# Placing the edges: the class one-hots' second layout, compared on VectorE or copied by ScalarE

## The chip, the cores and the metric

The kernel runs on one core of a Trainium2 chip. A core has five engines with an instruction stream each: TensorE (PE: matmuls, and PEld, the loading of their weights), VectorE (DVE), ScalarE (ACT), GpSimd (POOL) and SyncE (SP, which here issues DMAs). They wait for each other by semaphores. Matmuls write PSUM; the other operands lie in SBUF, 128 partitions wide. The metric is the device time of one execution in microseconds (us); the profile shows one profiled execution.

## The reference

Four layers of a graph network on 6250 nodes with 64 features and 206250 directed edges (`src`, `dst`), sorted by `dst`; behind each layer the node features are added and layer-normalised:

```python
edge_index = jnp.stack([src, dst])
x = _layernorm(x + _L0_gnn_ref(x, edge_index, ...))               # hypergraph convolution, twice segment_sum
x = _layernorm(x + _L1_gnn_ref(x, edge_attr_64, ..., src, dst))   # MLP on [edge, x[dst], x[src]], segment_sum by dst
x = _layernorm(x + _L2_gnn_ref(x, edge_index, ...))               # sigmoid(k[dst] + q[src]) * v[src], segment_sum by dst
x = _layernorm(x + _L3_gnn_ref(x, edge_index))                    # segment_sum of x[src], scaled by degrees
```

All four need the edges grouped, so that gathers and segment sums become matmuls with one-hot matrices.

## The kernel before

Nodes are dealt into NB = 49 blocks of 128. The first stage of interest, `place_edges`, gives every edge a slot. It works in 49 windows, one for each block of `dst`; a window holds 128 partitions x WT = 36 edges, and an edge's class is the block of its `src`. A slot is (window, class, rank among the edges of that class), with 128 slots to a window and class.

For a window w the stage does, by engine:

- VectorE, `match_classes` (L1825): one-hots `ohx` of the class, laid out class by class, 49 x 36 (the 36 edges of a class side by side), in two buffers.
- TensorE, `count_before` (L930, L934): how many edges of a class stand ahead of an edge within its column, and totals of the columns, into PSUM.
- ScalarE, `keep_totals` (L1326, L1327): the totals to SBUF. `repeat_pay` (L1318): three bf16 values of each edge (class + 1, and the two numbers that are to be put into slots), each four times side by side, into `pay4`.
- TensorE, `add_tiles_before` (L943): the totals of earlier columns are added. ScalarE, `keep_before` (L1335, L1337): the counts to SBUF.
- A round later, VectorE, `spread_classes` (L1851): the same one-hots again, but laid out edge by edge, 36 x 52 (49 classes and three that match nothing), into the one buffer `spread`, by comparing the repeated class with a row of numbers. `pick_before` (L1834): the counts times `ohx`; TensorE, `ranks_of` (L952), sums them over the classes; ScalarE, `keep_rank` (L1344, L1345).
- Another round later, VectorE, `match_slots` (L1841): one-hots of the rank, 36 x 128.
- VectorE, `weigh` (L1862, two instructions): `spread` times each of the two numbers, 36 x 52 each, into `wpay`.
- TensorE, `fill_slots` (L962): 36 matmuls of rank one-hots by `wpay`, which put the numbers into slots. ScalarE, `keep_slots` (L1354, L1355); TensorE, `rows_of` (L970); ScalarE, `keep_rows` (L1360).

The order on each engine is written out by hand, in a function `body` for each engine that runs once a window, with work of the window itself and of one to three windows before it. VectorE's: match_classes(w), spread_classes(w-1), pick_before(w-1), match_slots(w-2), weigh(w-1). ScalarE's: keep_totals(w), repeat_pay(w), keep_rows(w-3), keep_before(w), keep_rank(w-1), keep_slots(w-2). TensorE's: count_before(w), rows_of(w-3), add_tiles_before(w), ranks_of(w-1), fill_slots(w-2). Engines meet through semaphores that count windows (`oh_made`, `tots_kept`, `pay4_made`, `spread_made`, `pay_made` and so on). Behind every seventh window VectorE also runs `put_rows` (L1874 to L1878), which works out the row in memory that each edge's features go to.

Meanwhile GpSimd fetches the edges' features and scatters them to those rows by indirect DMAs (L774), 36 for each window, starting in this stage and going on long behind it. When the slots are known, SP stores them (L503) and `make_counts` begins; the MLP pass over edges loads a window's scattered features by L561.

Of the kernel before, what the change touches and what calls it, by code (L numbers as in the profile page):

```python
# [22 lines left out]
P = 128  # L23
NB = -(-N // P)
# [7 lines left out]
WT = 36  # L32
# [15 lines left out]
NB4 = -(-NB // 4) * 4  # L48
# [8 lines left out]
def build(nc, x, src, dst, feat, W1, b1, W2, b2, We1, be1, We2, be2, Wn1, bn1, Wn2, bn2,  # L57
# [4 lines left out]
    bf16 = mybir.dt.bfloat16  # L62
    ARENA = 147 * 1024
    ALU = mybir.AluOpType
    ACT = mybir.ActivationFunctionType
# [3 lines left out]
    with ctx:  # L69
# [28 lines left out]
        def carve(kb, n, dt=f32, parts=P):  # L98

            a = int(kb * 256)  # L100
            size = {f32: 4, i32: 4, bf16: 2}[dt] * n
            b = a + -(-size // 4)
            assert b * 4 <= ARENA, (kb, n)
            v = arena[0:parts, a:b]
            return v if dt is f32 else v.bitcast(dt)[:, 0:n]
# [55 lines left out]
        iota1 = sb("iota1", [P, P], bf16)  # L161
# [30 lines left out]
        q_i = carve(61, NB * WT, i32)  # L192
        class_b = carve(140, NB * WT, bf16)
        pay = carve(68, 3 * NB * WT, bf16).rearrange("p (k n) -> p k n", k=3)
        pay4 = [carve(66 + i, 3 * WT * 4, bf16) for i in range(2)]
        spread = carve(61.5, WT * NB4, bf16)
        ohx = [carve(79 + 4 * i, NB * WT, bf16) for i in range(2)]
        before = carve(87, NB * WT, bf16)
# [216 lines left out]
        def later(w, c, n):  # L415

            return not isinstance(w, int) or w * NC + c >= n
# [819 lines left out]
        def _(act):  # L1237
# [76 lines left out]
            def place_edges():  # L1314
                def repeat_pay(w, odd):
                    if later(w, 0, 2):
                        act.wait_ge(pay_made, w - 1)
                    nc.scalar.activation(pay4[odd].rearrange("p (k t a) -> p k t a", k=3, a=4),  # L1318
                                         pay[:, :, bass.ds(w * WT, WT)].rearrange("p k (t a) -> p k t a", a=1)
                                         .to_broadcast((P, 3, WT, 4)), ACT.Copy).then_inc(pay4_made, 1)  # L1320

                def keep_totals(w, odd):
                    act.wait_ge(tots_made, w + 1)
                    if later(w, 0, 1):
                        act.wait_ge(before_made, w)
                    nc.scalar.activation(tots[odd][0:RCH, 0:CHUNKS_R - 1], PS[0:RCH, 2048:2048 + CHUNKS_R - 1], ACT.Copy)  # L1326
                    nc.scalar.activation(tots[odd][0:WT, CHUNKS_R - 1:CHUNKS_R], PS[0:WT, 2048 + CHUNKS_R - 1:2048 + CHUNKS_R], ACT.Copy)\  # L1327
                        .then_inc(tots_kept, 1)

                def keep_before(w):  # L1330
                    act.wait_ge(before_made, w + 1)
                    if later(w, 0, 1):
                        act.wait_ge(prod_made, w)
                    n = 16 * RCH
                    nc.scalar.activation(before[:, 0:n].rearrange("p (k n) -> p k n", k=4),  # L1335
                                         PS[:, 0:2048].rearrange("p (k n) -> p k n", k=4)[:, :, 0:4 * RCH], ACT.Copy)
                    nc.scalar.activation(before[:, n:NB * WT], PS[:, 1536 + 4 * RCH:1536 + 4 * RCH + NB * WT - n], ACT.Copy)\  # L1337
                        .then_inc(before_kept, 1)

                def keep_rank(w, odd):  # L1340
                    act.wait_ge(rank_made, w + 1)
                    if later(w, 0, 2):
                        act.wait_ge(ohr_made, w - 1)
                    nc.scalar.activation(rank[:, bass.ds(w * WT, WT)], PS[:, 2560:2560 + WT], ACT.Copy)  # L1344
                    nc.scalar.activation(rank4[odd].rearrange("p (t a) -> p t a", a=4),  # L1345
                                         PS[:, 2560:2560 + WT].rearrange("p (t a) -> p t a", a=1).to_broadcast((P, WT, 4)), ACT.Copy)\
                        .then_inc(rank_kept, 1)

                def keep_slots(w):
                    act.wait_ge(slots_made, w + 1)  # L1350
                    if later(w, 0, 1):
                        act.wait_ge(rows_made, w)
                    o = PS[:, 3072:3072 + 2 * NB4].rearrange("p (k b) -> p k b", k=2)[:, :, 0:NB]
                    nc.scalar.activation(sd1[:, 0:2 * NB].rearrange("p (k b) -> p k b", k=2), o, ACT.Copy)  # L1354
                    nc.scalar.activation(SD[:, bass.ds(w * (2 * NB), 2 * NB)].rearrange("p (k b) -> p k b", k=2), o, ACT.Copy)\  # L1355
                        .then_inc(sd_kept, 1)

                def keep_rows(w):
                    act.wait_ge(rows_made, w + 1)
                    nc.scalar.activation(rowsT[:, bass.ds(w * P, P)], PS[0:2 * NB, 3584:3584 + P], ACT.Copy)\  # L1360
                        .then_inc(rows_kept, 1)

                def body(w, odd, last=None):
                    if last is None or last < NB:
                        keep_totals(w, odd)
                        repeat_pay(w, odd)
                    if not isinstance(w, int) or w >= 3:
                        keep_rows(w - 3)
                    if last is None or last < NB:
                        keep_before(w)  # L1370
                    if not isinstance(w, int) or 1 <= w <= NB:
                        keep_rank(w - 1, 1 - odd)
                    if not isinstance(w, int) or 2 <= w <= NB + 1:
                        keep_slots(w - 2)
                for w in range(3):
                    body(w, w % 2)
                with act.Fori(0, (NB - 3) // 2) as i:
                    body(i * 2 + 3, 1)
                    body(i * 2 + 4, 0)
                for w in range(NB, NB + 3):  # L1380
                    body(w, w % 2, w)
# [226 lines left out]
        def _(dve):  # L1608
            done = [0]

            def step(ins):

                done[0] += 1
                ins.then_inc(dve_step, 1)
                dve.wait_ge(dve_step, done[0])
# [175 lines left out]
            def place_edges():  # L1791
# [22 lines left out]
                step(TS(pay[:, 2, :], t_f, 1.0, None, ALU.add))  # L1814
                step(STT(t_f, r_f, 1.0, q_f, ALU.add, ALU.mult))
                step(TS(class_b, t_f, -1.0, None, ALU.add))
                step(V.tensor_copy(pay[:, 0, :], t_f))

                step(TT(by_w(r_f), by_w(r_f), over(wrow), ALU.add))
                def match_classes(w, odd):  # L1820

                    if later(w, 0, 2):
                        dve.wait_ge(before_made, w - 1)
                        dve.wait_ge(prod_made, w - 1)
                    TT(ohx[odd].rearrange("p (b t) -> p b t", b=NB),  # L1825
                       class_b[:, bass.ds(w * WT, WT)].rearrange("p (a t) -> p a t", a=1).to_broadcast((P, NB, WT)),
                       classes.rearrange("p (b t) -> p b t", b=NB), ALU.is_equal).then_inc(oh_made, 1)
# [15 lines left out]
                       iota1[:, :].rearrange("p (t s a) -> p t s a", t=1, a=4).to_broadcast((P, WT, P // 4, 4)), ALU.is_equal)\  # L1843
                        .then_inc(ohr_made, 1)

                def spread_classes(w, odd):

                    dve.wait_ge(pay4_made, w + 1)
                    if later(w, 0, 1):
                        dve.wait_ge(pay_made, w)  # L1850
                    TT(spread.rearrange("p (t b a) -> p t b a", t=WT, a=4),  # L1851
                       pay4[odd][:, 0:4 * WT].rearrange("p (t b a) -> p t b a", t=WT, b=1).to_broadcast((P, WT, NB4 // 4, 4)),
                       iota1[:, 0:NB4].rearrange("p (t b a) -> p t b a", t=1, a=4).to_broadcast((P, WT, NB4 // 4, 4)),
                       ALU.is_equal).then_inc(spread_made, 1)

                def weigh(w, odd):

                    if later(w, 0, 2):
                        dve.wait_ge(slots_made, w - 1)
                    dve.wait_ge(spread_made, w + 1)  # L1860
                    for k in range(2):
                        last = TT(wpay[odd].rearrange("p (t k b a) -> p t k b a", t=WT, k=2, a=4)[:, :, k, :, :],  # L1862
                                  spread.rearrange("p (t b a) -> p t b a", t=WT, a=4),
                                  pay4[odd][:, (k + 1) * 4 * WT:(k + 2) * 4 * WT].rearrange("p (t b a) -> p t b a", t=WT, b=1)
                                  .to_broadcast((P, WT, NB4 // 4, 4)), ALU.mult)
                    last.then_inc(pay_made, 1)

# [12 lines left out]
                def body(w):  # L1880
                    if w < NB:
                        match_classes(w, w % 2)
                    if 1 <= w <= NB:
                        spread_classes(w - 1, (w - 1) % 2)
                        pick_before(w - 1, (w - 1) % 2)
                    if 2 <= w <= NB + 1:
                        match_slots(w - 2, w % 2)
                    if 1 <= w <= NB:
                        weigh(w - 1, (w - 1) % 2)
# [393 lines left out]
```

## Time and profile before

| | |
|---|---|
| median of 3 runs | 5025.95 us (5022.54 to 5045.77) |
| profiled execution | 5042.94 us, span 5041.3 us |
| busy over the span | PE 88%, PEld 81%, DVE 67%, ACT 49%, POOL 55% |
| mean granted clock of TensorE | 0.958 of full speed |
| place_edges | about 110 to 503 us of the span |

Shares over the span are an average of stages. The stage of the change lies in slices 1 to 3 of the 40 slices, counted from 0 (126 us each), which read for VectorE 9, 9, 9, for ScalarE 4, 4, 3, and for PE 7, 7, 7 tenths. What counts is the row of rounds in it: one round for a window, and which engine has no hole in a round.

### The profile page before, as it was taken

The page shows a single profiled execution, that of the slowest core. Times are in us where ns is not written, and L with a number is a line of the kernel's source. Part 1 is how long each engine was busy: PE and PEld are TensorE (multiplying, and loading weights), DVE is VectorE, ACT ScalarE, POOL GpSimd, SP SyncE. Part 2 cuts the span into 40 slices and gives each one's busy share as a digit, 9 for nine tenths or more (in the row PEclk, how much of TensorE's full clock was granted, in tenths as well). Part 3 has the DMA queues.
Part 4 walks back from the last instruction along what each step waited for, and adds up shares of the span by engine and source line. Part 5 has one row for each costly group of instructions (what it writes and reads, how often), then busy time and mean ns, then how long its engine had stood idle before and what let it go on. Part 6 is the DMA issues. An engine that isn't in the chain of part 4 may idle for free.

```text
span 5041.3 us, 159792 instructions
## 1 busy us (share of the span) xinstructions
PE 4444.6 (88%) x63712; PEld 4066.0 (81%) x63712; DVE 3382.8 (67%) x4404; ACT 2481.3 (49%) x3929; POOL 2752.8 (55%) x2387
## 2 busy tenths in 40 slices
PE   1777899969999979999999999999869889988587
PEld 0666788869999978888888888888668888888587
DVE  5999899951111066666666666666459999999812
ACT  0443888840000056666665666666436556655300
POOL 0488666556666678888787877674003333333200
PEclk9998999989999989999999999999969999999898
DMA  5940788899999865555555555554225445545396
GB/s 176 378 142 26 278 319 316 315 279 408 368 418 416 357 191 174 175 172 170 175 168 174 171 171 174 169 169 160 78 69 171 158 158 172 166 164 167 105 389 264
DMA packets 537948, 1092.71 MB, mean 217 GB/s; under 512 B 116347, under 2 KB 444881, under 8 KB 530476
## 3 DMA queue, kind: packets, MB, share of 16 engines
q1 hardware_dynamic: 456762, 973.40, 54.8%
q0 software_dynamic: 73696, 111.71, 7.1%
q8 instruction: 382, 6.26, 0.5%
q10 hardware_dynamic: 7056, 0.91, 0.1%
q14 instruction: 52, 0.43, 0.0%
HBM read 781.88 MB, written 307.92 MB: 216 GB/s over the span
## 4 chain that ended last, share of the span: by engine, by line
PE 56%; DVE 27%; issue 8%; DMA 6%; ACT 2%; SPq 1%; DVEq 1%; POOL 0%; ACTq 0%; POOLq 0%
PE PS L1072 10%; PE PS L1186 9%; PE PS L1162 8%; PE PS L1166 8%; PE PS L1174 7%; DVE arena L2101 5%; DVE arena L2129 4%; DVE arena L2123 4%; DVE arena L2109 4%; PE PS L1143 3%; DVE arena L1905 3%; PE PS L1109 3%; PE PS L1008 3%; DMA arena<-cnt_t 2%; DVE arena L1862 2%
## 5 line engine op out<-in xcount | busy, mean ns | idle before, releaser
L774 POOL DMA_INDIRECT feat_slot<-SK,sidx_p x1764 | 2244.9, 1273 | 912.0 <-issue 478.9
L1162 PE MATMUL PS<-arena 128*128 128x128 bf16 x14406 | 1447.8, 221 | 45.1 <-DVE arena L2109 24.0
L1166 PE MATMUL PS<-arena 128*128 128x128 bf16 (+2 forms) x14406 | 1405.7, 207 | 0.0
L1162 PEld LDWEIGHTS PS<-arena 128*128 128x128 bf16 x14406 | 984.9, 99 | 51.1 <-issue 46.5
L1166 PEld LDWEIGHTS PS<-arena 128*128 128x128 bf16 x14406 | 950.2, 99 | 0.1
L2129 DVE TENSOR_TENSOR arena<-arena 128x896 f32<-128x896 f32 (+1 forms) x686 | 584.7, 852 | 431.7 <-ACT arena L1528 429.7
L708 POOL TENSOR_TENSOR arena<-arena 128x448 bf16<-128x448 f32 x343 | 355.7, 1037 | 894.0 <-ACT arena L1537 894.0
L1537 ACT ACTIVATE arena<-arena 128x896 bf16<-128x896 f32 (+1 forms) x686 | 523.6, 763 | 536.7 <-DVE arena L2129 535.5
L1186 PE MATMUL PS<-arena 128*128 128x384 bf16 (+1 forms) x4802 | 708.8, 288 | 73.7 <-POOL arena L708 64.1
L1072 PE MATMUL PS<-arena 128*128 128x192 bf16 (+1 forms) x7203 | 614.5, 248 | 105.7 <-DVE arena L1956 61.7
L1072 PEld LDWEIGHTS PS<-arena 128*128 128x128 bf16 x7203 | 606.1, 98 | 112.6 <-DVE arena L1956 62.0
L2101 DVE TENSOR_SCALAR arena<-arena,pnum 128x1792 bf16<-128x1792 bf16 x686 | 648.9, 946 | 0.0
L1186 PEld LDWEIGHTS PS<-arena 128*128 128x128 bf16 x4802 | 389.7, 98 | 264.8 <-POOL arena L708 89.2
L2139 DVE TENSOR_TENSOR arena<-arena 128x896 bf16<-128x896 f32 x343 | 374.6, 1092 | 166.2 <-ACT arena L1537 166.2
L2109 DVE TENSOR_TENSOR arena<-sd,iota 128x896 bf16<-128x896 bf16 x686 | 421.7, 615 | 0.0
L1174 PE MATMUL PS<-wtwo,arena 64*128 64x128 f32 x4802 | 398.8, 287 | 0.0
L1008 PE MATMUL PS<-arena 128*128 128x128 bf16 x4802 | 335.3, 220 | 52.0 <-DVE arena L1905 49.0
L1905 DVE TENSOR_TENSOR arena<-sd,iota 128x1792 bf16<-128x1792 bf16 x343 | 359.3, 1082 | 8.9 <-DMA slot_rows<-arena 8.9
L1174 PEld LDWEIGHTS PS<-wtwo,arena 64*128 64x128 f32 x4802 | 333.1, 187 | 35.7 <-issue 0.2
L1008 PEld LDWEIGHTS PS<-arena 128*128 128x128 bf16 x4802 | 284.1, 98 | 94.1 <-issue 47.2
L1403 ACT ACTIVATE arena<-PS 128x896 bf16<-128x896 f32 x343 | 314.6, 917 | 71.7 <-PE PS L1008 62.5
L1505 ACT ACTIVATE arena<-PS 128x512 f32<-128x512 f32 x343 | 204.7, 597 | 269.7 <-PE PS L1174 268.2
(239 smaller groups left out, 5158.1 us busy)
## 6 DMA issues: line engine op xcount, KB each, us to landing
arena<-slot_rows SPq DMA_DIRECT2D x686, 448.0 KB
arena<-cnt_t SPq DMA_DIRECT2D x147, 896.0 KB
arena<-cnt_t SPq DMA_DIRECT2D x147, 672.0 KB
feat_slot<-zero SPq DMA_DIRECT2D x7, 10976.0 KB, 67.5
cnt_t<-arena SPq DMA_DIRECT2D x49, 1568.0 KB
cnt_s<-arena SPq DMA_DIRECT2D x49, 1568.0 KB
arena<-feat_slot SPq DMA_DIRECT2D x343, 224.0 KB
SK<-in_edge_attr_dram POOLq DMA_DIRECT2D x196, 288.0 KB
```

Source lines behind the costliest of these rows:

```text
L774: pool.indirect_dma_start(feat_slot, bass.IndirectOffsetOnAxis(ap=sidx_p[odd][:, n:n + 1].bitcast(u32), axis=0), fwin[h][:, t * D:(t + 1) ...
L1008: last = nc.tensor.matmul(to[:, cut], one[:, cut], two[:, cut], start=True, stop=True)
L1072: last = nc.tensor.matmul(PS[:, at:at + w3], ring[u % RING][:, of:of + P], esplit[:, (i * CH + w) * w3:(i * CH + w + 1) * w3], start=u == ...
L1162: last = nc.tensor.matmul(PS[:, to:to + P], selS[c][:, cut], qsplit[:, (b * 3 + s) * H:(b * 3 + s + 1) * H], start=s == 0 and (k != 4 or j ...
L1166: last = nc.tensor.matmul(PS[:, to:to + w_], selT[c][:, cut], dsplit[odd][:, s * w_:(s + 1) * w_] if k == 4 else dsplit5[:, bass.ds(w * (3 ...
L1174: last = nc.tensor.matmul(PS[:, to:to + P], fT[i][rows, pair_of[j] * P:(pair_of[j] + 1) * P], wtwo[rows, :], start=False, stop=True, skip_ ...
L1186: last = nc.tensor.matmul(o, sumT[c][:, j * P:(j + 1) * P], parts[:, :, place_of[j] if k == 4 else j, :], start=c == 0 and j == 0, stop=c ...
L1537: nc.scalar.activation(parts_[i][:, n:2 * n], hid[i][:, 0:n], ACT.Copy).then_inc(msg_mid, 1)
L1905: V.tensor_tensor(hot[c].rearrange("p (b s a) -> p b s a", b=2 * CH, a=4), of.to_broadcast((P, 2 * CH, P // 4, 4)), iota1[:, :].rearrange( ...
L2101: V.tensor_scalar(sel[c], sel[c], pnum1[:, 0:1], None, ALU.is_equal)
L2109: V.tensor_tensor(sumT[c].rearrange("p (b s a) -> p b s a", b=CH, a=4), sum4[odd][:, c * CH * 4:(c + 1) * CH * 4].rearrange("p (b s a) -> ...
L2129: V.tensor_tensor(hid[i][:, 0:CH * w_], hid[i][:, 0:CH * w_], parts_[i][:, 0:CH * w_], ALU.subtract)\
```

## The change

VectorE no longer makes the edge-by-edge one-hots by a comparison of its own. ScalarE copies them out of `ohx`, reading it across (for an edge its 49 classes, 36 elements apart) and writing them side by side, at the end of its round (`turn_classes`). The three columns that match nothing are zeroed once. With no comparison left that needs the repeated class, that value is neither made nor repeated: `pay4` holds two values in place of three. `match_classes`, which overwrites `ohx`, waits for the copy of two windows before; `weigh` waits for `pay4` itself.

```diff
-        pay4 = [carve(66 + i, 3 * WT * 4, bf16) for i in range(2)]
+        pay4 = [carve(66 + i, 2 * WT * 4, bf16) for i in range(2)]
...
-                    nc.scalar.activation(pay4[odd].rearrange("p (k t a) -> p k t a", k=3, a=4),
-                                         pay[:, :, bass.ds(w * WT, WT)].rearrange("p k (t a) -> p k t a", a=1)
-                                         .to_broadcast((P, 3, WT, 4)), ACT.Copy).then_inc(pay4_made, 1)
+                    nc.scalar.activation(pay4[odd].rearrange("p (k t a) -> p k t a", k=2, a=4),
+                                         pay[:, 1:3, bass.ds(w * WT, WT)].rearrange("p k (t a) -> p k t a", a=1)
+                                         .to_broadcast((P, 2, WT, 4)), ACT.Copy).then_inc(pay4_made, 1)
+
+                def turn_classes(w, odd):
+                    act.wait_ge(oh_made, w + 1)
+                    if later(w, 0, 1):
+                        act.wait_ge(pay_made, w)
+                    nc.scalar.activation(spread.rearrange("p (t b) -> p t b", t=WT)[:, :, 0:NB],
+                                         ohx[odd].rearrange("p (b t) -> p t b", b=NB), ACT.Copy).then_inc(spread_made, 1)
...
                     if not isinstance(w, int) or 2 <= w <= NB + 1:
                         keep_slots(w - 2)
+                    if last is None or last < NB:
+                        turn_classes(w, odd)
+                act.wait_ge(oh_made, 1)
...
-                step(V.tensor_copy(pay[:, 0, :], t_f))
+                step(V.memset(spread.rearrange("p (t b) -> p t b", t=WT)[:, :, NB:NB4], 0.0))
...
                         dve.wait_ge(prod_made, w - 1)
+                        dve.wait_ge(spread_made, w - 1)
...
-                def spread_classes(w, odd):
-
-                    dve.wait_ge(pay4_made, w + 1)
-                    if later(w, 0, 1):
-                        dve.wait_ge(pay_made, w)
-                    TT(spread.rearrange("p (t b a) -> p t b a", t=WT, a=4),
-                       pay4[odd][:, 0:4 * WT].rearrange("p (t b a) -> p t b a", t=WT, b=1).to_broadcast((P, WT, NB4 // 4, 4)),
-                       iota1[:, 0:NB4].rearrange("p (t b a) -> p t b a", t=1, a=4).to_broadcast((P, WT, NB4 // 4, 4)),
-                       ALU.is_equal).then_inc(spread_made, 1)
...
                         dve.wait_ge(slots_made, w - 1)
+                    dve.wait_ge(pay4_made, w + 1)
                     dve.wait_ge(spread_made, w + 1)
...
-                                  pay4[odd][:, (k + 1) * 4 * WT:(k + 2) * 4 * WT].rearrange("p (t b a) -> p t b a", t=WT, b=1)
+                                  pay4[odd][:, k * 4 * WT:(k + 1) * 4 * WT].rearrange("p (t b a) -> p t b a", t=WT, b=1)
...
-                        spread_classes(w - 1, (w - 1) % 2)
```

## Rows read from the trace of the kernel before

**Rows 1.** The chain that ended last, 60 to 560 us: start us, us, what.
```profile
178.07 2.55 DVE arena L1841
...
454.11 2.54 DVE arena L1841
```
**Rows 2.** Busy us of PE, PEld, DVE, ACT, POOL in seven rounds; clock, DMA share, GB/s.
```profile
233.00:288.00 55.00, 42.93 (x868) 36.40 (x868) 54.79 (x49) 22.76 (x68) 47.95 (x24) 0.91 1.03 367
```
**Rows 3.** Groups by line, 100 to 500 us: count, busy us, mean ns, idle before.
```profile
L1841 DVE TENSOR_TENSOR arena<-arena,iota 128x4608 bf16<-128x4608 bf16 x49 | 124.7, 2546 | 0.0
L1862 DVE TENSOR_TENSOR arena<-arena 128x1872 bf16<-128x1872 bf16 x98 | 106.1, 1121 | 0.0
...
L1335 ACT ACTIVATE arena<-PS 128x1728 bf16<-128x1728 f32 x49 | 78.9, 1610 | 33.3 <-PE PS L943 33.3
...
L1851 DVE TENSOR_TENSOR arena<-arena,iota 128x1872 bf16<-128x1872 bf16 x49 | 54.9, 1121 | 2.2 <-ACT arena L1318 2.1
```
**Rows 4.** VectorE in order of time, from one round: start us, us, line.
```profile
302.69 1.06 DVE L1825 TENSOR_TENSOR arena<-arena 128x1764 bf16<-128x1764 bf16 x1
...
303.68 1.12 DVE L1851 TENSOR_TENSOR arena<-arena,iota 128x1872 bf16<-128x1872 bf16 x1
...
304.72 1.06 DVE L1834 TENSOR_TENSOR arena<-arena 128x1764 bf16<-128x1764 bf16 x1
```
**Rows 5.** TensorE and ScalarE in order of time, two rounds at 2.4 GHz.
```profile
231.30 0.92 PE L930 MATMUL PS<-arena,upperb 128*128 128x432 bf16 x4 [1.25 <-DVE arena L1825]
...
250.23 0.18 ACT L1326 ACTIVATE tots<-PS 108x16 bf16<-108x16 f32 x1 [0.84 <-PE PS L934]
...
250.52 1.05 PE L943 MATMUL PS<-prefix,tots 108*128 108x108 bf16 x17 [0.16 <-ACT tots L1327]
...
253.06 1.82 PE L962 MATMUL PS<-arena 128*128 128x104 bf16 x36
...
255.06 0.25 ACT L1355 ACTIVATE SD<-PS 128x98 f32 x1
```
**Rows 6.** The same, a round at 1.2 GHz.
```profile
241.04 1.65 PE L930 MATMUL PS<-arena,upperb 128*128 128x432 bf16 x4 [3.42 <-DVE arena L1825]
...
243.33 0.18 ACT L1326 ACTIVATE tots<-PS 108x16 bf16<-108x16 f32 x1 [5.28 <-PE PS L934]
...
243.62 1.76 PE L943 MATMUL PS<-prefix,tots 108*128 108x108 bf16 x17 [0.19 <-ACT tots L1327]
...
249.15 0.25 ACT L1355 ACTIVATE SD<-PS 128x98 f32 x1
```
**Rows 7.** Groups by line, and single lines (min/median/max ns): what copies take.
```profile
L1403 ACT ACTIVATE arena<-PS 128x896 bf16<-128x896 f32 x343 | 314.6, 917 | 71.7 <-PE PS L1008 62.5
L1318 ACT ACTIVATE arena<-arena 128x432 bf16 (+1 forms) x49 | 27.3, 557 | 0.0
L708 POOL TENSOR_TENSOR arena<-arena 128x448 bf16<-128x448 f32 x343 | 355.7, 1037 | 894.0 <-ACT arena L1537 894.0
L1973 DVE COPY st<-arena x1: 202/202/202, 1068.6 to 1068.6; 128x49 f32<-128x49 f32 x1
L1990 DVE COPY st<-arena x7: 171/171/173, 1115.0 to 1328.3; 128x7 f32<-128x7 f32 x7
```
**Rows 8.** The stage's ends, in order of time, and the line L1817.
```profile
114.11 0.18 ACT L1326 ACTIVATE tots<-PS 108x16 bf16<-108x16 f32 x1 [35.29 <-PE PS L934]
...
486.18 0.18 ACT L1326 ACTIVATE tots<-PS 108x16 bf16<-108x16 f32 x1 [1.59 <-PE PS L934]
...
503.49 0.42 SPq L503 DMA_DIRECT2D slot_rows<-arena  x1
L1817 DVE CAST arena<-arena x1: 1079/1079/1079, 107.5 to 107.5; 128x1764 bf16<-128x1764 f32 x1
```
**Rows 9.** The last scatter of features, and the last window's first load of them.
```profile
3490.68 0.97 POOL L774 DMA_INDIRECT feat_slot<-SK,sidx_p  x1 [0.30 <-issue]
3540.95 0.34 SPq L561 DMA_DIRECT2D arena<-feat_slot  x1
```

## The prediction, made before the changed kernel ran

> **What bounds the kernel now.** I read the slices of the page first: the change lies in place_edges, about 110 to 503 of the 5041 us, where VectorE is busy in nine to ten tenths and TensorE and ScalarE in part. Then the chain of waits over that stretch [rows 1]: inside the stage it names VectorE's lines and its issue alone, and the same line comes back every 55.2 us: (454.11 - 178.07) / 5 = 55.2 us for seven rounds, 7.887 us each. The stage's windows agree: 54.8 of 55 us busy on VectorE, 42.9 on TensorE, 22.8 on ScalarE [rows 2]. So today's round is VectorE's own sum, without a hole. TensorE's granted clock is 0.91 there: part of the stretch ran at 1.2 GHz, the rest at 2.4.
>
> **What is taken from VectorE.** L1851, 1.12 us by itself [rows 3]. Its instructions overlap a little, so the price is its slot, start to start: 303.68 to 304.72, 1.04 us [rows 4]. VectorE's round falls to 7.887 - 1.04 = 6.85 us (put_rows, once in seven rounds, included). Were VectorE still the bound, 48 rounds would give back 50 us.
>
> **What is added to ScalarE.** It has the time: 22.8 us in 55. But it is busy inside a ring of waits, and the place of the copy decides. ScalarE's order in a round becomes keep_totals, repeat_pay, keep_rows, keep_before, keep_rank, keep_slots, turn_classes, and then keep_totals of the next round. Behind turn_classes stands that keep_totals, and TensorE's add_tiles_before waits for it, then (in TensorE's own order) ranks_of and fill_slots; keep_slots waits for fill_slots, and the new copy stands behind keep_slots. So ring = keep_totals to keep_slots, plus the whole copy. Its parts:
> - In a round at 2.4 GHz in which TensorE never waited for VectorE: L1326 starts at 250.23, L943 at 250.52, L962 at 253.06 for 1.82 us, and L1355 at 255.06. That is 4.83 us, and the next activation starts 0.15 later (L1355 takes 0.25, neighbours overlap by 0.10): 4.98 us [rows 5].
> - In a round at 1.2 GHz: 243.33 to 249.15, 5.82, and 0.15: 5.97 us [rows 6]. L943 is 1.76 us there, 1.05 in the other. Of its 49 rounds nine take 1.59 us or more and seven lie between; by their excess a quarter of the rounds is at the lower level. Mean: 4.98 + 0.25 x 0.99 = 5.23 us.
> - The copy's slot, its duration less the 0.10 of overlap.
> The rest has slack. The copy's wait for weigh of the round before costs nothing: weigh ends about 2.2 us after keep_totals starts, the copy comes 4.98 after. weigh now waits for a copy made just ahead of that keep_totals; behind it on VectorE stands the next match_classes, which TensorE's count_before needs some 4.6 us later, and 2.1 + 1.06 us [rows 3, 4] lie between: 1.4 us to spare. match_classes' new wait is for a copy a round older. repeat_pay, a third shorter (0.56 us now [rows 7]), lies beside L943: nothing.
>
> **The copy's duration is the open number.** It reads 1764 bf16 elements of SBUF 72 bytes apart, and no ScalarE row here steps from element to element. Lower end, ScalarE's rate on runs: (1610 - 917) / (1728 - 896) = 0.833 ns an element [rows 3, 7], and 557 - 432 x 0.833 = 197 ns fixed [rows 7]: 0.20 + 1.47 = 1.67 us. Upper end, the slowest engine's rate: POOL's L708, 1037 / 448 = 2.31 ns [rows 7]: 0.20 + 4.08 = 4.28 us. The one pair of rows that hops is VectorE's: copies of 49 and of 7 f32 elements 260 bytes apart take 202 and 172 ns, 0.71 ns for each further hop [rows 7], where its L1817 takes 1079 / 1764 = 0.61 with the start included [rows 8]. That puts some price on a hop, but on so short a run and another engine that I can't carry it over as a factor. I take the middle of the two ends, 3.0 us.
>
> The Trainium skill speaks against the change: Vector Engine (DVE) Microarchitecture Reference, 5.2 Measured stream behaviour on trn2, says that an SBUF port keeps its full rate only where its elements come in adjacent pairs, and that one source hopping at every element takes 1.73 ns in place of 1.05 (for some steps 2.5). It measured VectorE; carried to ScalarE, an estimate by that page would be 0.20 + 1764 x 1.73 = 3.25 us, and 5051 us for the kernel. The trace's 0.71 ns a hop does not show it, on 49 elements; no row here shows a long run.
>
> **The sum.** Ring: 5.23 + 2.90 = 8.13 us, above VectorE's 6.85, so the ring is the new bound, and above today's 7.887. L1326 starts first at 114.11 and last at 486.18 [rows 8]: 372.1 us for 48 rounds today. New: 48 x 8.13 = 390.2, less 3 for the first two rounds, which have no slot matmuls (L962, 1.82 us [rows 5]): 387.2, +15.1 us. Ahead of the stage a cast of 1.08 us goes (L1817 [rows 8]) and a memset of 108 elements comes, taken at a tenth of it: -1.0. Behind the last keep_totals it is 503.49 - 486.18 = 17.3 us to the store of the rows [rows 8]; new: 4.98 to the copy, 3.0, weigh 2.16, match_slots 2.55, fill_slots 1.82 [rows 3 to 5], and some 1.6 of copies and handovers: 16.1, -1.2. Total +13 us. put_rows costs nothing more, as VectorE now has 8.13 - 6.5 = 1.6 us free in each round.
>
> Behind the stage everything moves by this amount. The features' scatter on POOL runs from 192 us through two thirds of the kernel, and its last one starts at 3490.68, 50 us ahead of the first load for the last window [rows 9]: a rest that comes 13 us later widens this gap, and one that comes 45 us earlier does not close it.
>
> The profiled execution takes 5042.94 us, 1.6 around its span; 5042.94 + 12.9 = 5055.8. It lies 0.34% above the median shown: on that scale 5025.95 x 5055.8 / 5042.94 = 5039 us. Within 0.5% (25 us) is what a measurement of this kernel can't tell from no change, so the forecast is: no change that can be told, the gain on VectorE eaten by the ring.
>
> **Rivals.**
> - The copy runs at ScalarE's rate on runs, 1.67 us. Ring 4.98 + 1.57 = 6.55 at 2.4 GHz, 7.54 at 1.2; VectorE's 6.85 is then the bound in three rounds of four. Mean between 6.85 (VectorE's lead covers the rounds at 1.2) and 7.02: 6.94. 48 x 6.94 = 333.1, -39 us; -1.0 and -2.5 at the ends: -42.5, 4983 us. For it: the 0.833 ns holds over every ScalarE row, PSUM and SBUF, bf16 and f32, and the 0.71 ns a hop. Against: none of those rows hops. By the same sum the copy is 25 us of gain up to 2.2 us.
> - The other side: the hops cost as on the slowest row, 2.31 ns, at turn_classes itself: 4.28 us, ring 5.23 + 4.18 = 9.41, 48 x 9.41 - 3 = 448.7, +76.6, -1: +75, 5101 us. It decides from a copy of 2.7 us (break-even) and shows as slower from 3.25 us. For it: 72 bytes at every element, in the longest such run of the kernel. Against: the pair of VectorE rows.
> - With my copy of 3.0, TensorE waits longer for ScalarE, and its clock falls in every round: 5.97 + 2.90 = 8.87, 48 x 8.87 - 3 = 422.8, +50.7, -2: 5074 us. For it: today's lower rounds come behind long idle stretches, as the one of 3.42 us during put_rows [rows 6]. Against: the new one is the copy less count_before, about 1.5 us, and a round began at 2.4 behind 1.25 [rows 5].
>
> **How the numbers follow.** Copy under 2.2 us: 0.35; 2.2 to 3.25, the forecast: 0.37; above: 0.21; clock down: 0.07. So faster 0.35, same 0.36, slower 0.29. Signs being this open, the range takes both: 4978 (the first rival with every round at VectorE's 6.85) to 5085 (a copy of 3.7, or 3.0 with the clock down), which leaves out the far end. The forecast's own range is 5000 to 5051.
>
> **What would show it.** ScalarE's new group at turn_classes: its mean is the copy; under 2.2 or over 3.25 us refutes my value. The spacing of L1825's counterpart: 8.1 us, VectorE with 1.5 us idle a round and weigh waiting for ScalarE, TensorE's add_tiles waiting for keep_totals behind the copy. If VectorE is still without holes at 6.85, the ring isn't the bound. If the copy is 3 us and the rounds 7 us, the ring is wrongly read. The stretches behind 503 us should only be shifted; if not, something else was touched.

## The result and the profile after

The changed kernel takes 5152.17 us (median of 10 runs, 5135.75 to 5181.71), the kernel before 5046.68 us on the same chips (10 runs, 5022.54 to 5067.41): ratio 1.0215, 95% interval 1.0182 to 1.0247. That is some 105 us slower. Forecast were 5039 us, no change that can be told, in a range of 4978 to 5085 us: the time lies above it.

The profiled execution after takes 5136.87 us, span 5134.9, 93.6 longer than the span before. The stage is where it is lost. SP's store of the slot rows, which closes it, comes at 617.11 us in place of 503.49 [rows 8]: +113.6 us.

```profile
617.11 0.42 SPq L503 DMA_DIRECT2D slot_rows<-arena  x1
```

Behind it everything is only shifted up to about 3800 us: the first load of scattered features by 110.8 us (1787.81 to 1898.58), the matmuls of the third layer's tables by 113.7 (3695.55 to 3809.21). The 20 us that are then missing come from TensorE's clock in those tables (last section).

One stretch of the stage after, as in [rows 2]: busy us of PE, PEld, DVE, ACT, POOL; granted clock, DMA share, GB/s.

```profile
350.00:450.00 100.00, 76.08 (x1214) 69.34 (x1215) 68.28 (x57) 61.11 (x108) 83.56 (x62) 0.66 0.12 35
```

VectorE, busy without a hole before, is idle for a third of the time; ScalarE rose from 41% to 61% and is not full either; TensorE's mean granted clock fell from 0.91 to 0.66. No engine is full, so the engines wait for each other. The chain of waits after, 60 to 620 us by line, says through whom:

```profile
by line: PE PS L962 26.0%; issue 19.7%; PE PS L943 15.3%; PE PS L952 13.3%; PE PS L930 6.3%; PE PS L934 4.1%; ACT tots L1333 1.6%; DMA slot_rows<-arena 1.5%; SPq L423 1.3%; SPq L424 1.2%; ACT arena L1326 1.0%; PE PS L970 0.8%; ACTq L1367 0.
```

VectorE's lines, which filled it before [rows 1], are gone from its head; TensorE's stand in their place. The groups after, 100 to 620 us (count, busy us, mean ns, idle before and its releaser), answer to [rows 3]:

```profile
L1326 ACT ACTIVATE arena<-arena 128x1764 bf16<-128x1764 bf16 x49 | 164.4, 3354 | 0.0
L962 PE MATMUL PS<-arena 128*128 128x104 bf16 x1764 | 155.5, 285 | 3.8 <-DVE arena L1852 3.8
...
L1864 DVE TENSOR_TENSOR arena<-arena 128x1872 bf16<-128x1872 bf16 x98 | 106.7, 1130 | 137.8 <-ACT arena L1326 137.7
L943 PE MATMUL PS<-prefix,tots 108*128 108x108 bf16 (+1 forms) x833 | 85.5, 287 | 116.9 <-ACT tots L1334 116.9
```

Line numbers are those of each run's own kernel: L1326 is now the new copy, 3.35 us each, and keep_totals is L1333 and L1334. VectorE's weigh (L1864) waits for the copy 138 us in all; before, it did not wait [rows 3]. TensorE's add_tiles_before (L943) waits 117 us for the keep_totals behind the copy; before, it waited 10:

```profile
L943 PE MATMUL PS<-prefix,tots 108*128 108x108 bf16 (+1 forms) x833 | 60.7, 231 | 10.0 <-ACT tots L1327 9.8
```

One round after, in order of time (start us, us, engine, line):

```profile
351.73 0.17 ACT L1333 ACTIVATE tots<-PS 108x16 bf16<-108x16 f32 x1
...
351.96 2.18 DVE L1864 TENSOR_TENSOR arena<-arena 128x1872 bf16<-128x1872 bf16 x2 [1.53 <-ACT arena L1326]
...
351.99 1.76 PE L943 MATMUL PS<-prefix,tots 108*128 108x108 bf16 x17 [2.46 <-ACT tots L1334]
...
353.69 1.65 PE L952 MATMUL PS<-arena,identb 128*128 128x36 bf16 x49
...
355.17 3.22 PE L962 MATMUL PS<-arena 128*128 128x104 bf16 x36
...
358.23 0.91 PE L930 MATMUL PS<-arena,upperb 128*128 128x432 bf16 x4
358.43 0.25 ACT L1361 ACTIVATE sd<-PS 128x98 bf16<-128x98 f32 x1 [2.58 <-PE PS L962]
...
358.71 3.35 ACT L1326 ACTIVATE arena<-arena 128x1764 bf16<-128x1764 bf16 x1
...
361.94 0.17 ACT L1333 ACTIVATE tots<-PS 108x16 bf16<-108x16 f32 x1
```

This is the ring that the prediction names, each step set off by the one before it: keep_totals (L1333), add_tiles_before, ranks_of, fill_slots, keep_slots (L1361), the copy, the next keep_totals. From 351.73 to the copy 6.98 us, the copy's slot 3.23: rounds of 10.2 us (mean over 35 rounds 10.24), against 7.887. TensorE is idle for 2.46 us ahead of L943, and L943's 1.76 us are those of 1.2 GHz [rows 6], where 2.4 GHz gives 1.05 [rows 5]; the 36 slot matmuls (L962) take 3.22 us in place of 1.82 [rows 5]. At 358.23 L930 runs at 2.4 GHz again (0.91 us, as in [rows 5]), and from the fifth round on L943 and L930 repeat these times in every round.

So there are three suspects: the price of a hop (3.35 us for the copy), the copy's place in ScalarE's order, and the clock.

### The profile page after: what moved, and what is told of

Its sections match the earlier page's. It is cut to its first block, busy times and chain, and to the rows that moved or that the text cites. A ratio compares the mean times of both kernels' runs of the same rounds, so it can differ in the third digit from the quotient of the medians.

```text
span 5134.9 us, 159794 instructions
## 1 busy us (share of the span) xinstructions
PE 4497.9 (88%) x63712; PEld 4128.1 (80%) x63712; DVE 3337.0 (65%) x4355; ACT 2628.3 (51%) x3978; POOL 2667.6 (52%) x2387
## 4 chain that ended last, share of the span: by engine, by line
PE 61%; DVE 22%; issue 7%; DMA 6%; ACT 2%; SPq 1%; DVEq 1%; ACTq 0%; POOL 0%; POOLq 0%
PE PS L1072 9%; PE PS L1186 8%; PE PS L1162 8%; PE PS L1166 8%; PE PS L1174 7%; DVE arena L2102 5%; DVE arena L2130 4%; DVE arena L2110 4%; DVE arena L2124 3%; PE PS L1143 3%; PE PS L1109 3%; PE PS L962 3%; DVE arena L1906 2%; PE PS L1008 2%; DMA arena<-cnt_t 2%
## 5 line engine op out<-in xcount | busy, mean ns | idle before, releaser
L774 POOL DMA_INDIRECT feat_slot<-SK,sidx_p x1764 | 2159.6, 1224 | 924.4 <-issue 467.3
```

The lines of the kernel that those rows point to most:

```text
L774: pool.indirect_dma_start(feat_slot, bass.IndirectOffsetOnAxis(ap=sidx_p[odd][:, n:n + 1].bitcast(u32), axis=0), fwin[h][:, t * D:(t + 1) ...
```

## Experiments

The comparison with the kernel before is by the time at which SP's store of the slot rows starts, and by the mean round (keep_totals to keep_totals, 35 rounds from the eleventh on), both read off the profile; times of single runs stand beside them only. Two profiles of one kernel (third and seventh experiment) give 465.69 and 465.03 us, 7.02 and 6.99 us.

**The copy without hops.** In `turn_classes` the copy reads its elements side by side; the kernel leaves out the turning:

```diff
-                                         ohx[odd].rearrange("p (b t) -> p t b", b=NB), ACT.Copy)
+                                         ohx[odd].rearrange("p (t b) -> p t b", b=NB), ACT.Copy)
```

> The copy of 1764 elements stays in its place in ScalarE's order, but reads them side by side (the turning is left out, so the one-hots are wrong). Theory (the copy lengthens the ring of waits, its price is the hop of 72 bytes at every element, and a longer wait drops TensorE's clock): the copy falls from 3.35 to about 1.67 us, TensorE's clock is up in most rounds, the round is 6.9 to 7.3 us and the store of the slot rows comes at 455 to 475 us (617 in the changed kernel, 503 in the one before), about 4985 to 5010 us in all. Rival (the clock falls for another reason than the copy's length): round 8.5 to 8.7 us, store at about 543 us. Rival (ScalarE is slow on this tile whatever the steps): copy and round as in the changed kernel, 10.2 us.

Measured: store at 457.87 us, round 6.90, 4976.09 us (one run; 5049.69 for the kernel before beside it). The copy's group and one stretch of the stage:

```profile
L1326 ACT ACTIVATE arena<-arena 128x1764 bf16<-128x1764 bf16 x49 | 82.2, 1678 | 0.0
```
```profile
350.00:450.00 100.00, 83.63 (x1829) 72.59 (x1826) 99.58 (x86) 67.30 (x160) 86.04 (x52) 0.97 0.10 29
```

The same count of elements in half the time: 1678 in place of 3354 ns, so 1.68 us of the copy are hops. VectorE is full again (99.6 of 100 us) in rounds of 6.90 us, put_rows included: its 7.887 less the 1.04 of L1851 is 6.85. Most of the 50 us that the change aims at is there when the copy is short, 45.6 us at the store, and the clock is up (0.97). (The whole execution is shorter by more; the rest is TensorE's clock in the third layer's tables, last section.) What this can't tell is how much of the loss is the copy's length and how much the clock, as both changed.

**The hops on the writing side.** The same values in class order:

```diff
-                    nc.scalar.activation(spread.rearrange("p (t b) -> p t b", t=WT)[:, :, 0:NB],
-                                         ohx[odd].rearrange("p (b t) -> p t b", b=NB), ACT.Copy)
+                    nc.scalar.activation(spread.rearrange("p (t b) -> p b t", t=WT)[:, 0:NB, :],
+                                         ohx[odd].rearrange("p (b t) -> p b t", b=NB), ACT.Copy)
```

> The same copy in the same place, but in class order: it reads side by side and writes with hops of 104 bytes. If only reads pay for hops: copy about 1.67 us, and rounds as in the run that reads side by side, 6.9 to 7.3 us. If writes pay as reads do: copy 3.3 us and the round 10.2 us. If a hop on writing costs part of it (2.2 to 2.6 us): 7.6 to 8.1 us with the clock up in three rounds of four, 9.2 to 9.6 us with it down.

Measured: none of the three. The copy takes 7.98 us, round 13.66, store at 791.71 us, 5329.94 us.

```profile
L1326 ACT ACTIVATE arena<-arena 128x1764 bf16<-128x1764 bf16 x49 | 391.2, 7983 | 0.0
```

A hop on writing costs 4.4 ns an element, more than twice one on reading. Against the changed kernel the round grows by 3.42 us where the copy grows by 4.63: the slot matmuls took 2.09 us here, not 3.22.

**The copy in another place.** Ahead of `keep_slots`, in ScalarE's `body`:

```diff
+                    if last is None or last < NB:
+                        turn_classes(w, odd)
                     if not isinstance(w, int) or 2 <= w <= NB + 1:
                         keep_slots(w - 2)
-                    if last is None or last < NB:
-                        turn_classes(w, odd)
```

> The hopping copy stands ahead of keep_slots in place of behind it, everything else as in the changed kernel. Theory (the place in ScalarE's order puts the copy on the ring; there it would lie beside ranks_of and fill_slots): round 7.0 us with TensorE at 2.4 GHz, 8.7 us if it stays at 1.2 GHz, store of the slot rows at 460 to 545 us. Rival (ScalarE's busy time as such is the bound, or VectorE waits for the copy wherever it stands): 10.2 us as in the changed kernel.

Measured: store at 465.69 us, round 7.02, 5025.76 us (5049.69 before, one run each). The copy takes 3.44 us, no less than in the changed kernel. One round in order of time:

```profile
355.55 1.81 PE L962 MATMUL PS<-arena 128*128 128x104 bf16 x36
...
356.24 3.42 ACT L1326 ACTIVATE arena<-arena 128x1764 bf16<-128x1764 bf16 x1
...
359.51 0.29 ACT L1361 ACTIVATE sd<-PS 128x98 bf16<-128x98 f32 x1
...
359.77 0.24 ACT L1333 ACTIVATE tots<-PS 108x16 bf16<-108x16 f32 x1
```

The copy now starts while TensorE does the slot matmuls; keep_slots stands right behind it and keep_totals 0.26 us later, and neither waits. A stretch of the stage:

```profile
350.00:450.00 100.00, 83.24 (x1770) 73.72 (x1766) 98.79 (x84) 90.53 (x155) 85.08 (x56) 0.93 0.10 30
```

VectorE is full again (98.8 of 100 us), and the long copy costs 0.12 us a round against the short one (7.02, 6.90). That ScalarE's busy time is the trouble falls: it is busy for 90.5 of 100 us here, with the same copies, and the stage is 38 us shorter than in the kernel before. As the clock is up too (0.93), this again moves two suspects.

**The clock alone.** 24 matmuls a round where TensorE waits for ScalarE, everything else as in the changed kernel; their columns of PSUM are read by nobody:

```diff
                     if last is None or last < NB:
+                        for _ in range(24):
+                            nc.tensor.matmul(PS[:, 3328:3456], identb[:, :], upperb[:, :], start=True, stop=True)
                         add_tiles_before(w, odd)
```

> 24 more matmuls a round on TensorE, between rows_of and add_tiles_before, into columns of PSUM that nobody reads, where TensorE waits for ScalarE's copy; the rest as in the changed kernel, the copy at 3.35 us. Theory (the ring is the copy plus 4.98 us at 2.4 GHz, and the rest of the loss is the clock, which stays down because TensorE waits for the copy): clock at 2.4 GHz, slot matmuls 1.82 us in place of 3.22, round 4.98 + 3.25 = 8.2 us, store of the slot rows at about 520 us in place of 617. Rival (the copy alone makes the loss, the clock is only a sign of it): round at 10.2 us or more.

Measured: store at 513.97 us, round 7.94, 5058.09 us (one run; the kernel before: median 5042.23 of 11). A stretch of the stage, and one round:

```profile
350.00:450.00 100.00, 84.62 (x1863) 76.29 (x1861) 86.41 (x76) 78.85 (x138) 85.38 (x55) 1.00 0.10 30
```
```profile
262.12 1.50 PE L979 MATMUL PS<-upperb,identb 128*128 128x128 bf16 x24
264.47 0.22 ACT L1335 ACTIVATE tots<-PS 108x16 bf16<-108x16 f32 x1
...
264.76 1.05 PE L943 MATMUL PS<-prefix,tots 108*128 108x108 bf16 x17 [1.13 <-ACT tots L1336]
...
267.00 1.81 PE L962 MATMUL PS<-arena 128*128 128x104 bf16 x36
...
269.12 3.38 ACT L1328 ACTIVATE arena<-arena 128x1764 bf16<-128x1764 bf16 x1
```

This is the run that divides the loss. Copy (3.40 us), place and order are those of the changed kernel, and TensorE does more work, not less; the granted clock is 1.00, the slot matmuls take 1.81 us, and 103.1 of the 113.6 us are gone. What is left, 10.5 us, is the price of the ring at 2.4 GHz. Its parts read off the rows: 264.47 to 269.12, 4.65 us to the copy, and 3.28 us for the copy's slot, 7.93. The rival falls; the theory's 8.2 was 0.3 too long, by the 4.98 of the prediction (below).

**The ring without the saving on VectorE.** The kernel before, `spread_classes` and `repeat_pay` as they were, plus a copy that nobody reads, behind keep_slots:

```diff
+                def turn_classes(w, odd):
+                    act.wait_ge(oh_made, w + 1)
+                    nc.scalar.activation(turned.rearrange("p (t b) -> p t b", t=WT)[:, :, 0:NB],
+                                         ohx[odd].rearrange("p (b t) -> p t b", b=NB), ACT.Copy).then_inc(turned_made, 1)
...
                         keep_slots(w - 2)
+                    if last is None or last < NB:
+                        turn_classes(w, odd)
...
                         dve.wait_ge(prod_made, w - 1)
+                        dve.wait_ge(turned_made, w - 1)
```

> The kernel before, with its comparison on VectorE as it was, and the hopping copy added on ScalarE at the place where the changed kernel has it, into a buffer that nobody reads (match_classes waits for the copy of two rounds before, as in the changed kernel). Theory (the ring through ScalarE and TensorE is the only bound of the changed kernel, so that what left VectorE is worth nothing there): round 10.2 us, store of the slot rows at 615 to 618 us, as in the changed kernel. Rival (VectorE waiting for the copy, in weigh, is part of the loss): round clearly under 10.2 us. Rival (what left VectorE still counts): over 10.2, up to 11.3 us.

Measured: store at 614.64 us, round 10.24, as in the changed kernel to the hundredth; 5156.27 us. VectorE has its comparison back, weigh does not wait for the copy, and the round is the same: the 1.04 us a round taken from VectorE are worth nothing in the changed kernel, and weigh's long wait for the copy costs nothing either. Both rivals fall. (The equality is not exact to the hundredth in its parts: the copy takes 0.03 us more here, 3.38, and the slot matmuls 0.03 less, 3.20, as TensorE's clock changes within the round.) A stretch of it, clock included, reads like the changed kernel's, but for VectorE, which fills a part of its holes:

```profile
350.00:450.00 100.00, 76.44 (x1220) 69.58 (x1221) 77.09 (x65) 62.07 (x109) 85.08 (x56) 0.66 0.10 30
```

**The order, timed.** The kernel of the third experiment again, in five rounds.

> The changed kernel with the copy ahead of keep_slots, timed against the kernel before. By its first profile the stage ends 38 us earlier than in the kernel before (465.6 against 503.5 us), and nothing behind it depends on this: 0.7 to 0.8% faster, give or take the kernel's own spread of 20 us between executions. Rival (the 38 us are given back behind the stage, where the features' scatter is late): no change.

Measured: 5003.47 us (median of 6, 5001.41 to 5006.82) against 5042.23 (11 runs): ratio 0.9923, interval 0.9900 to 0.9945. It is 0.8% faster than the kernel before and, by the ratios, about 2.9% faster than the changed one (1.0215 / 0.9923). The stage's 38.5 us (store at 465.03) arrive: the last slot matmuls end 38.5 us earlier, and the last products of the program 38.1.

**The price of a step.** Ten copies ahead of the stage, each on a line of its own; one for reading and one for writing stand for all:

```diff
+                nc.scalar.activation(flat[:, 0:1760].rearrange("p (a b) -> p a b", b=16), upperb[:, :].rearrange("p (a b s) -> p a b s", a=1, s=8)[:, :, :, 0].to_broadcast((P, 110, 16)), ACT.Copy).then_inc(probe, 1)
...
+                nc.scalar.activation(flat[:, 0:7040].rearrange("p (a b s) -> p a b s", b=110, s=8)[:, :, :, 0], upperb[:, 0:110].rearrange("p (a b) -> p a b", a=1).to_broadcast((P, 8, 110)), ACT.Copy).then_inc(probe, 1)
```

> The price of a step by itself: ten copies of bf16 on ScalarE ahead of the stage, where it has nothing to do, into a buffer that nobody reads (the rest is the kernel with the copy ahead of keep_slots). Six read 1664 to 1760 elements at steps of 1, 2, 4, 8, 16 and 32 elements and write side by side; four write 1760, 1760, 880 and 440 elements at steps of 2, 4, 8 and 16 and read side by side. Theory (a price for each element that is not next to the one before, whatever the distance): 0.85 ns an element at step 1, and the 1.79 ns of the changed kernel's copy at every step from 4 on; writes at 4.4 ns, as in the run that wrote with hops. Rival (the price grows with the distance, so that 72 bytes is a bad case): under 1.2 ns at steps up to 8, more at 16 and 32.

Measured, in order of time: six reads at steps of 1, 2, 4, 8, 16 and 32 elements of two bytes, then four writes at 2, 4, 8 and 16:

```profile
78.84 1.59 ACT L1318 ACTIVATE arena<-upperb 128x1664 bf16<-128x1664 bf16 x1
80.46 1.64 ACT L1320 ACTIVATE arena<-upperb 128x1728 bf16<-128x1728 bf16 x1
82.14 1.80 ACT L1322 ACTIVATE arena<-upperb 128x1760 bf16<-128x1760 bf16 x1
83.97 3.38 ACT L1324 ACTIVATE arena<-upperb 128x1760 bf16<-128x1760 bf16 x1
87.38 3.44 ACT L1326 ACTIVATE arena<-upperb 128x1760 bf16<-128x1760 bf16 x1
90.85 3.27 ACT L1328 ACTIVATE arena<-upperb 128x1760 bf16<-128x1760 bf16 x1
94.15 2.17 ACT L1330 ACTIVATE arena<-upperb 128x1760 bf16<-128x1760 bf16 x1
96.35 4.12 ACT L1332 ACTIVATE arena<-upperb 128x1760 bf16<-128x1760 bf16 x1
100.50 4.12 ACT L1334 ACTIVATE arena<-upperb 128x880 bf16<-128x880 bf16 x1
104.65 2.12 ACT L1336 ACTIVATE arena<-upperb 128x440 bf16<-128x440 bf16 x1
```

With 0.19 us fixed (557 ns for 432 elements [rows 7] and 1678 for 1764 give 0.84 ns an element and 193 ns), a read costs 0.84 ns at steps of 2 and 4 bytes, 0.91 at 8, and then 1.81, 1.84 and 1.75 at 16, 32 and 64 bytes: one jump, flat behind it. (These reads go over one row of 128 elements again and again.) The copy of the changed kernel, at 72 bytes, is on it: (3354 - 193) / 1764 = 1.79. The rival of a price that grows with distance falls; the theory was wrong on where it sets in (at 16 bytes, not at 8) and on writes, which rise in steps: 1.12 ns at 4 bytes, 2.23 at 8, 4.46 and 4.37 at 16 and 32.

## Why the prediction was wrong, by its own steps

- **The bound before and the saving on VectorE: right, and idle.** 1.04 us a round left VectorE; it counts where VectorE is the bound (6.90 us a round without hops), and for nothing in the changed kernel.
- **The ring's order: right.** The prediction's order of steps is that of the round above, and its slack elsewhere held: weigh's wait costs nothing, match_classes starts right behind weigh, and count_before right behind the slot matmuls.
- **The copy, 3.0 us: 12% short.** It is 3.35, above the 3.25 at which the prediction gave its value up. The middle of two far ends was a guess; the Trainium skill's figure for one source that hops at every element (Vector Engine (DVE) Microarchitecture Reference, 5.2 Measured stream behaviour on trn2), quoted there, was 1.73 ns and so 3.25 us by estimate, and the trace comes near it on ScalarE: 1.79 ns. That section's condition, adjacent pairs, does not show on ScalarE's reads, where elements 8 bytes apart took 0.91 ns each; its 2.5 ns is of both sources or of the destination, not of one source. The 0.71 ns from VectorE's copies of 49 and 7 elements, which the prediction held against the rule, did not carry over. The copy's slot in the ring is 3.23 us, not 2.90: worth 0.33 us a round.
- **The mean of the ring up to the copy, 5.23 us: the step that failed.** It took a quarter of the rounds at 1.2 GHz, as before; in the changed kernel every round from the fifth on is there, and the ring up to the copy is 6.98. Two things were wrong in it. First the count of such rounds: the rival that the clock falls in every round had a chance of 0.07, because the new idle stretch was put at 1.5 us and held against one of 1.25; it is 2.46 us: the copy is 0.35 us longer, and count_before starts 0.48 us ahead of it (358.23, 358.71), so that less of TensorE's work lies beside it than the estimate had. (The quarter itself holds, though eleven, not nine, of the 49 rounds before have an L943 of 1.59 us or more, and five lie between.) Second the price of such a round: 5.97 us came from a round [rows 6] whose clock rose again before it ended, so that fill_slots took only 2.16 us (line below); in the changed kernel it takes 3.22. At 2.4 GHz the error went the other way: 4.98 held a wait for VectorE in front of L962 (253.06 comes 2.54 us after L943's start [rows 5], 2.24 in the run with the added matmuls), and the ring up to the copy is 4.65.

```profile
246.80 2.16 PE L962 MATMUL PS<-arena 128*128 128x104 bf16 x36
```

- **The sum.** Ring 6.98 - 5.23 = 1.75 and copy 0.33: a round is 10.24 us in place of 8.13. From the first keep_totals to the last it is 482.8 us (114.66 to 597.45) where 387.2 were forecast, 95.6 more; the first keep_totals comes 0.55 later than before, where 1.0 earlier was forecast; and from the last one to the store it is 19.7 us where 16.1 were forecast. These three make up the 100.7 us between the forecast's 13 and the 113.6. With the clock up, the changed kernel's stage would have been 10.5 us longer, near the forecast's 13, but by luck: a ring that was 0.58 us too long would have made good a copy's slot that was 0.38 too short (3.28, not 2.90).
- **The rivals.** The slower one by hops at 2.31 ns named the right side for half of the reason: its copy was too dear and its clock too good. The rival on the clock had the mechanism and half of the price, 50 us. The range's top, 5085, is above what the sum gives for a copy of 3.7 us, about 5073; 5152 is outside either way.
- **Behind the stage: right.** All is shifted, and the scatter was in time: its last one starts at 3434.23 us, 220 us ahead of the last window's first load.

What stays open is when exactly the clock falls and rises. A 2.46 us wait ahead of L943 goes with a mean clock of 0.66; with 7 us of waiting a round (hops on the writing side) the mean of the same stretch is 0.76, and the slot matmuls took 2.09 us, not 3.22. The runs show that work in the gap lifts it, not how long a gap it takes.

## What to carry to other kernels

Idle time of an engine is not room for work: read where in its order the work would stand, and what waits behind it. Ahead of a wait for another engine the copy was nearly free (0.12 us a round), behind it its whole length stood in the ring; the one swap of two calls is worth 2.9%. And where the bound moves from an engine that is never idle to a ring through TensorE, price TensorE's steps at its lower clock as well, from a round that stays there to its end.

## What the runs showed of the hardware that was not expected

- ScalarE's price for a step, in bytes between neighbouring elements: reads 0.84 ns (2 and 4), 0.91 (8), 1.75 to 1.84 (16 to 72); writes 1.12 (4), 2.23 (8), 4.4 to 4.5 (16 to 104). The Trainium skill (Advanced Engine Details and Errata, SBUF Cachelines) has SBUF in lines of 16 bytes that want at least two hits each for the full rate. The reads agree: at 8 bytes there are two on a line, at 16 one. The writes do not: they pay with two on a line (2.23 ns at 8 bytes) and already with four (1.12 at 4), against 0.84 side by side.
- More work made the stage shorter: 24 matmuls a round that nobody needs took 103 us off it, with TensorE's mean granted clock at 1.00 in place of 0.66.
- The same code, far behind the change, ran at either level of the clock from one profiled execution to another. The matmuls of the tables ahead of the third layer in the kernel before, in the changed kernel, and in the run with the ring alone (columns as above):

```profile
3692.00:3746.00 54.00, 52.53 (x245) 52.24 (x245) 23.03 (x51) 24.82 (x44) 0.00 (x0) 0.50 0.30 87
```
```profile
3806.00:3837.00 31.00, 28.80 (x245) 28.61 (x245) 22.38 (x51) 24.96 (x45) 0.00 (x0) 0.94 0.52 151
3802.00:3856.00 54.00, 52.53 (x245) 52.23 (x245) 23.06 (x51) 25.02 (x45) 0.00 (x0) 0.50 0.29 88
```

The same 245 matmuls take 52.5 or 28.8 us. This accounts for the 20 us by which the spans differ less than the stages: the run with the ring alone has the changed kernel's rounds and the slow tables, and its span is 113.3 us longer than before, not 93.6. Of the nine profiled kernels only the changed one and the one without hops had these matmuls at 2.4 GHz; why is open. The difference is well within the spread among runs of one kernel (46 us for the changed one).
